# A fused graph-attention kernel: the prologue's order and who splits W

### What is the reference?

```python
Wh = x @ W
s_i, s_j = Wh @ a[:512, 0], Wh @ a[512:, 0]
e = leaky(s_i[:, :, None] + s_j[:, None, :])       # leaky: slope 0.2 below zero
e = where(adj > 0, e, -9e15)
h = einsum('bij,bjf->bif', softmax(e, axis=1), Wh)
out = layernorm(x + leaky(h))
```

### What was edited?

- POOL no longer touches W: ACT writes the high part from W and its scale, DVE the low part (one scalar_tensor_tensor) just behind the first mask. The buffer w_scaled goes.
- DVE first takes all 16 row sums s1, then W's scale and x's largest sum, then s2 of the first four tiles. The other three groups of s2 are taken at the heads of steps l = 10, 14 and 17 (LATER), where all three stood at l = 10.
- The first two tiles of x are loaded for the split before the loop, and x's scale, the split and the transposition of tile 0 move from l = 11 to l = 10, ahead of the first mask; tile 1 stays at l = 12.
- ACT rectifies tiles 0 and 1 ahead of the loop instead of 0 to 3; tiles 2 to 5 follow one to a step in l = 11 to 14 (before: tiles 4 and 5 in l = 11 and 12).

```diff
     FIRST, LAST = 4, STEPS + 4
+    LATER = {STEPS - 6: 1, STEPS - 2: 2, STEPS + 1: 3}
     ALPHA = 0.2
...
         early_lo = prob_lo[:, :, :].bitcast(f32).rearrange("p t (c d) -> p (t c) d", d=D)
-        w_sb, w_scaled, a_sb = early_lo[:, 0:KT, :], early_lo[:, KT:2 * KT, :], early_lo[:, 2 * KT:2 * KT + 2, :]
+        w_sb, a_sb = early_lo[:, 0:KT, :], early_lo[:, KT:KT + 2, :]
         x_first = prob_hi[:, :, :].bitcast(f32).rearrange("p t (c d) -> p (t c) d", d=D)
...
         wtop_spread = sem("wtop_spread")
-        wscaled_done = sem("wscaled_done")
         whi_done = sem("whi_done")
...
+        def x_place(b, l):
+            if (b, l) == (-1, STEPS - SCORE - 1):
+                return 0, 0
+            if (b, l) == (-1, STEPS - SCORE) or not real(b, l, SCORE):
+                return None
+            return place(b, l + SCORE)
         def follows(b):
...
                         ).then_inc(adj_in[k % RING], 16)
-                if real(b, l, TURN):
+                if real(b, l, TURN) and (b, l) not in ((-1, STEPS - TURN), (-1, STEPS - TURN + 1)):
...
                     store(b, e)
-                if real(b, l, SCORE):
-                    turn_x(b, l)
-            def turn_x(b, l):
-                pb_, pt = place(b, l + SCORE)
+                if x_place(b, l):
+                    turn_x(*x_place(b, l))
+            def turn_x(pb_, pt):
                 wait(sp, xlo_done, pb_, STEPS, pt + 1)
...
                              x_rows[0, GT * k:GT * k + GT, :, :].rearrange("t p d -> p t d")).then_inc(xfirst_in[k], 16)
+            for t in range(2):
+                sp.dma_start(x_sb[:, t, :], x_rows[0, t, :, :]).then_inc(x_in[t], 16)
             run(sp, step)
...
-            pool.wait_ge(wtop_part, 6)
-            nc.gpsimd.tensor_scalar(w_scaled, w_sb, wscale, None, ALU.mult).then_inc(wscaled_done, 1)
-            pool.wait_ge(wscaled_done, 1)
-            nc.gpsimd.tensor_copy(w_hi[:, :, :], w_scaled).then_inc(whi_done, 1)
-            pool.wait_ge(whi_done, 1)
-            nc.gpsimd.tensor_tensor(w_lo[:, :, :], w_scaled, w_hi[:, :, :], ALU.subtract).then_inc(wlo_done, 1)
             run(pool, step)
...
-                act.wait_ge(sums_vec, GT + GT * (k + 1))
+                act.wait_ge(sums_vec, GT * (k + 1))
                 for t in range(GT * k, GT * k + GT):
...
                 wait(act, main_done, pb_, IT * STEPS, IT * GT * (pt // GT - 1))
-                if (pb_, pt) == (0, 0):
-                    act.wait_ge(sums_vec, 2 * STEPS)
+                if pb_ == 0 and pt < 2 * GT:
+                    act.wait_ge(sums_vec, STEPS + 2 * pt + 2)
                     act.wait_ge(sums_act, STEPS)
...
-            def split_x(b, l):
-                pb_, pt = place(b, l + SCORE)
+            def split_w():
+                act.wait_ge(wtop_part, 6)
+                nc.scalar.activation(w_hi[:, :, :], w_sb, ACT.Copy, scale=wscale).then_inc(whi_done, 1)
+            def split_x(pb_, pt):
                 wait(act, x_in[pt % 2], pb_, 16 * STEPS // 2, 16 * (pt // 2 + 1))
...
                 soon = b < 0 and l < STEPS
-                if real(b, l, SCORE) and soon:
-                    split_x(b, l)
+                due = x_place(b, l)
+                if due and soon:
+                    split_x(*due)
                 if real(b, l, SCORE):
                     exponential(b, l)
-                    if not soon:
-                        split_x(b, l)
+                    if due and not soon:
+                        split_x(*due)
                 pb_, pt = place(b, l + RECT)
-                if upfront(pb_, pt + GT - 1) and not first_group(pb_, pt + GT - 1):
-                    rectify(pb_, pt + GT - 1)
+                if upfront(pb_, pt + 1) and pt > 0:
+                    rectify(pb_, pt + 1)
                 if real(b, l, RECT) and not upfront(pb_, pt):
...
             sum_first(2)
-            for k in range(1, GROUPS):
-                diagonals_first(k)
-                take_spread_first(k - 1)
-            take_spread_first(GROUPS - 1)
+            diagonals_first(1)
+            take_spread_first(0)
+            sum_first(3)
+            diagonals_first(2)
+            take_spread_first(1)
+            diagonals_first(3)
+            take_spread_first(2)
+            diagonal_of_max(0)
+            take_spread_first(3)
             rectify(0, 0)
+            split_w()
             rectify(0, 1)
-            sum_first(GROUPS - 1)
-            diagonal_of_max(0)
-            rectify(0, 2)
-            rectify(0, 3)
             run(act, step)
...
                 wait(dve, unscale_done, b, 1, 0)
+                if b == 0:
+                    dve.wait_ge(rect_done, 1)
                 nc.vector.reduce_max(xmax, aux[:, 0:P], AX.X).then_inc(spread_read, 1)
...
-            def low_x(b, l):
-                pb_, pt = place(b, l + SCORE)
+            def low_w():
+                dve.wait_ge(whi_done, 1)
+                nc.vector.scalar_tensor_tensor(
+                    out=w_lo[:, :, :], in0=w_sb, scalar=wscale, in1=w_hi[:, :, :],
+                    op0=ALU.mult, op1=ALU.subtract).then_inc(wlo_done, 1)
+            def low_x(pb_, pt):
                 wait(dve, xhi_done, pb_, STEPS, pt + 1)
...
-                if b < 0 and l == STEPS - TURN:
-                    for k in range(1, GROUPS):
-                        later_s2(k)
-                    largest_sum(0)
+                if b < 0 and l in LATER:
+                    later_s2(LATER[l])
+                if b < 0 and l == STEPS - SCORE - 1:
+                    scales(0)
+                    low_x(0, 0)
                 if real(b, l, SCORE):
...
                 if b < 0 and l == STEPS - SCORE:
-                    scales(0)
+                    low_w()
                 rows(l - 1, IT - 1)
...
                 if real(b, l, SCORE):
-                    low_x(b, l)
+                    if x_place(b, l):
+                        low_x(*x_place(b, l))
                     invert(b, l)
...
             dve.wait_ge(wa_done, 1)
-            done = sums_first((0,), 0, 0)
+            done = 0
+            for k in range(GROUPS):
+                done = sums_first((0,), k, done)
+            largest_w()
+            largest_sum(0)
             dve.wait_ge(wa_done, 2)
-            done = sums_first((1,), 0, done)
-            dve.wait_ge(sums_vec, done)
-            nc.vector.tensor_copy(s2[:, 0:GT], s2_next[:, 0:GT]).then_inc(s2_first, 1)
-            largest_w()
-            for k in range(1, GROUPS):
-                done = sums_first((0,), k, done)
+            later_s2(0)
             run(dve, step)
```

### What did one profiled run look like?

The page is one execution under the profiler, slowest core; times in us unless marked ns, Lnnn a source line. Parts: engine busy times, 40 slices in busy tenths (PEclk is TensorE's granted clock), DMA queues, the critical chain, the costliest instruction groups (busy, mean ns, idle before and its releaser), DMA issues.

```text
span 1858.3 us, 23955 instructions
## 1 busy us (share of the span) xinstructions
PE 1719.6 (93%) x7766; PEld 760.1 (41%) x7766; DVE 1596.0 (86%) x2437; ACT 1180.7 (64%) x1467; POOL 436.2 (23%) x401
## 2 busy tenths in 40 slices
PE   2599998999989999899998999989998999989997
PEld 0244443444434444344443444434443444434443
DVE  8869989898888988889798997979979899898656
ACT  4877655765667755677566766576665666557532
POOL 3001124120241203412034020431114211241007
PEclk9999999999999999999999999999999999999999
DMA  6997777786787778887777777778677777788414
GB/s 197 272 242 194 193 193 218 215 218 171 212 218 227 194 187 215 215 213 207 188 205 216 224 203 181 222 199 224 186 208 210 212 218 188 193 229 209 107 34 159
DMA packets 613805, 372.30 MB, mean 200 GB/s; under 512 B 416432, under 2 KB 547504, under 8 KB 613680
## 3 DMA queue, kind: packets, MB, share of 16 engines
q1 hardware_dynamic: 613680, 370.76, 74.4%
HBM read 236.45 MB, written 33.55 MB: 145 GB/s over the span
## 4 chain that ended last, share of the span: by engine, by line
issue 33%; PE 24%; DVE 17%; POOL 15%; DMA 5%; SPq 4%; ACT 0%; DVEq 0%; POOLq 0%; ACTq 0%
POOL acc L418 8%; PE main L683 6%; PE main L685 6%; PE main L684 6%; PE proj L662 5%; POOL vareps L423 5%; DMA x_ring<-in_x 4%; DVE prob_lo L872 3%; DVE acc L922 3%; DVE junk_d L776 2%; DVE score L861 2%; SPq L304 2%; DVE x_parts L909 1%; DVE mask L901 1%; POOL part_of L402 1%
## 5 line engine op out<-in xcount | busy, mean ns | idle before, releaser
L683 PE MATMUL main<-val_hi,prob_hi 128*128 128x512 f16 x2032 | 778.9, 383 | 58.9 <-ACT acc L553 50.8
L684 PE MATMUL main<-val_lo,prob_hi 128*128 128x512 f16 x2032 | 777.7, 383 | 0.0
L685 PE MATMUL main<-val_hi,prob_lo 128*128 128x512 f16 x2032 | 777.3, 383 | 0.0
L505 ACT ACTIVATE score<-si,s 128x2048 f32<-128x2048 f32 x124 | 247.3, 1995 | 173.1 <-DVE prob_lo L872 173.1
L662 PE MATMUL proj<-w_hi,xt 128*128 128x512 f16 x1024 | 326.9, 381 | 13.5 <-DMA xt<-x_parts 13.5
L683 PEld LDWEIGHTS main<-val_hi,prob_hi 128*128 128x128 f16 x2032 | 200.2, 99 | 316.8 <-ACT acc L553 60.9
L922 DVE TENSOR_TENSOR acc<-main,acc 128x512 f32<-128x512 f32 x384 | 260.9, 679 | 67.4 <-PE main L685 66.9
L872 DVE TENSOR_TENSOR prob_lo<-score,prob_hi 128x2048 f16<-128x2048 f32 x124 | 290.3, 2341 | 15.2 <-ACT prob_hi L529 15.2
L685 PEld LDWEIGHTS main<-val_hi,prob_lo 128*128 128x128 f16 x2032 | 200.4, 99 | 244.9 <-issue 8.8
L684 PEld LDWEIGHTS main<-val_lo,prob_hi 128*128 128x128 f16 x2032 | 200.4, 99 | 232.9 <-issue 7.7
L861 DVE CUSTOM_DVE_ANT_0 score<-mask_t,score 128x2048 f32<-128x2048 bf16 x124 | 286.2, 2308 | 0.0
(11 more groups left out here) (94 smaller groups left out, 1276.6 us busy)
## 6 DMA issues: line engine op xcount, KB each, us to landing
adj_sb<-in_adj SPq DMA_DIRECT2D x256, 512.0 KB, 4.7
x_ring<-in_x SPq DMA_DIRECT2D x240, 256.0 KB, 3.7
x_sb<-in_x SPq DMA_DIRECT2D x128, 256.0 KB, 5.2
out_y<-acc SPq DMA_DIRECT2D x28, 768.0 KB, 3.6
out_y<-acc SPq DMA_DIRECT2D x22, 512.0 KB, 3.2
prob_hi<-in_x SPq DMA_DIRECT2D x4, 1024.0 KB, 11.2
mask_t<-mask SPq DMA_TRANSPOSE x256, 3.3
xt<-x_parts SPq DMA_TRANSPOSE x128, 3.3
```

The lines of the kernel that those rows point to most:

```text
L505: nc.scalar.activation(score_of(b, t), si[:, :], ACT.Prelu, bias=s2[:, t:t + 1], alpha=ALPHA).then_inc(rect_done, 1)
L683: nc.tensor.matmul(main[k][:, :], ph, val_hi[:, first + j, :], start=(j == 0), stop=False)
L684: nc.tensor.matmul(main[k][:, :], ph, val_lo[:, first + j, :], start=False, stop=False)
L685: last = nc.tensor.matmul(main[k][:, :], pl, val_hi[:, first + j, :], start=False, stop=(j == GT - 1))
```

### How long did it take before?

| what | before |
|---|---|
| median of 3 runs | 1860.71 us (1859.53 to 1861.68) |
| profiled execution | 1860.07 us, span 1858.3 us |
| PE busy over the span | 1719.6 us (93%) |
| DVE, ACT, POOL busy | 1596.0 (86%), 1180.7 (64%), 436.2 us (23%) |
| granted PE clock | 0.987 of full |
| POOL on W: scale, high part, low part (L430, L432, L434) | 6.43, 2.33, 4.38 us, from 22.08 to 35.37 us |
| DVE L786, one row sum, undisturbed | 0.69 us (one every 0.62 us) |
| ACT L505, one rectify | 1.995 us mean |
| DVE L861, first mask added | starts at 50.23 us |
| PE L694, first attention matmul | starts at 69.14 us |

### Faster or slower?

New time over old: 0.9973, so close to no change.

| what | before | after |
|---|---|---|
| median | 1860.71 us (7 runs, 1859.53 to 1865.54) | 1856.02 us (7 runs, 1853.08 to 1857.67) |
| ratio, with its 95% interval | 1 | 0.9973 (0.9962 to 0.9983) |
| span of the profiled execution | 1858.3 us | 1855.3 us |
| granted PE clock, mean | 0.987 | 0.973 |

What follows compares the result with a forecast made beforehand. DVE was taken to set the pace until PE is full, PE having no gap from 100 us. Tile 2's mask 10.8 us earlier, less 2.7 (s2) and about 1.8 (rectifying): net 6.3 us, 1854.4 us, range 1850.5 to 1858.2.

Steps and rivals of the forecast that it cites:

- 9.0 us of DVE's stalls go: Prologue, DVE: three row sums slowed while POOL works on W lose 7.3 and 1.7 us, together 9.0 us, which go.
- W's low part: Work added to DVE before the mask of tile 2: some 2.3 us, judged by the length of a mask.
- A wait of 3.6 us for x's first split: New DVE wait of about 3.6 us: the split stands on ACT behind a rectify, W's high part and another rectify.
- The mask of tile 2 comes 10.8 us earlier: Early steps on DVE: savings less added work and wait should start the mask of tile 2 10.8 us earlier.
- Two groups of s2: Deferred past the first mask, saving 5.4 us; l = 14 gives back 2.7 us, l = 17 falls under PE's full steps.
- The wait of 2.3 us for x's load goes: Early steps, before the mask of tile 2: the 2.3 us wait for x's load was to disappear.
- the prediction's counter-case: Transfers pace the early steps: early gain given back waiting for masks, 2.7 us s2 loss remains, 1863.4 us; chance of slower 0.05.
- Rectifying in l = 13 and 14 costs 1.8 us: Steps l = 13 and 14: about 1.8 us of the gain go back because ACT now also rectifies there.
- What PE's first full step gains, the end gains: From 100 us on PE has no gap, so whatever its first full step gains was to be gained at the end.

### Why was the prediction right, and where it was not?

The main cause of the measured outcome: the kernel became faster because POOL no longer works on W, and only half of what that gives was kept, since the reordering gives the other half back. The gain itself is that DVE no longer stalls: in the kernel before, its row sums lost 9.0 us while POOL worked on W. With W's split moved to ACT and DVE alone, in the old order, the kernel took 1851.05 us against 1861.53 of before (ratio 0.9946, 0.9932 to 0.9959); with the reordering alone and W on POOL it took 1863.25 us (1.0006, 0.9995 to 1.0017); with both, 1856.02 us beside 1860.71 (0.9973, 0.9962 to 0.9983). With W on POOL the cost of the reordering is not clear of noise: its interval there is from 0.9 us faster to 3.2 us slower.

The prediction said 1854.4 us, 6.3 us faster, and 4.7 were measured, inside its range of 1850.5 to 1858.2. Point by point:

- **9.0 us of DVE's stalls go: right.** Three row sums had taken 4.14, 2.36 and 4.53 us while POOL worked on W; in the changed kernel all take 0.7. W's low part, which DVE took over, takes 2.35 us, as forecast. The Trainium skill, page "SBUF — State Buffer", section "SBUF: two separate sides", says that VectorE, in an operation with two SBUF inputs such as these sums, and GpSimd share a pair of SBUF ports by an exclusive lock held for a whole instruction. The traces agree that the one holds up the other: with W back on POOL, 8.2 us of DVE time are lost again, on other operations. They do not show a hold for the whole of it: POOL's first operation is recorded for 6.43 us, and within that time DVE lost 3.45 us once and ran two more sums at 0.68 us each.
- **A wait of 3.6 us for x's first split: right.** It is 3.46 us.
- **The mask of tile 2 comes 10.8 us earlier: too little.** It came 12.76 us earlier. Before, DVE also waited 1.47 us for the exponential of tile 0 and 1.83 us for the high part of its values; after, the first wait is gone and the second is 1.08 us, together 2.2 us, about the difference.
- **Two groups of s2, the row sums that bias each tile's score, go later, 5.4 us, and only 2.7 come back: this is the step that failed.** Both come back. The group at l = 14 delays the mask behind it by 2.71 us. The one at l = 17 was to fall under PE's full steps, but there DVE and ACT still feed PE: the next mask is 2.69 us later, and PE waits 1.50 us for ACT's copies of its results. This wait stands in every kernel here that takes a group at l = 17 (1.27 to 1.50 us) and in none that does not. The deferral also gave less than 5.4 us: with both groups back at l = 10 the first mask came only 2.4 us later, as they then fill most of DVE's wait for x's first split. And the group at l = 14 lengthens a gap of PE to 5.20 us, behind which PE runs at a granted clock of 0.50, the lower of its two levels (1.2 of 2.4 GHz), with matmuls 0.43 us apart; ACT then waits 3.54 us for the projection instead of 1.01, another 2.53 us. The Trainium skill, page "TensorE: Matmul & The Clock Gate", section "What's actually happening", says that the throttled state is the default and that activity lifts it; the trace agrees, with 0.50 behind the empty gap and 1.00 from 82 us on. This term was left at nothing in the prediction. With all groups of s2 back at l = 10 the changed kernel took 1851.88 us (ratio 0.9952, 0.9939 to 0.9965); with 12 idle matmuls in each of two gaps, 1852.51 us (0.9951, 0.9938 to 0.9964). These two intervals overlap that of the whole change at its edge, so the ratios alone would leave a doubt; the traces stand 3.1 and 3.8 us ahead of the whole change at the mask of tile 11.
- **The wait of 2.3 us for x's load goes: half right.** It went at tile 0 and came back at tile 2: the load was issued at 54.52 us, and ACT, now early, waited 2.70 us for it. That step, without its s2 group, took 9.91 us where it took 7.06. In this much the prediction's counter-case, that transfers set the pace of the early steps, came true. The load is not the only cause: with all groups of s2 back at l = 10 ACT does not wait for it, and the step still takes 9.70 us, as PE, behind a gap of 4.66 us, starts its matmuls 0.43 us apart and ACT waits 1.76 us for the projection. In the changed kernel the gap there is 4.39 us and the pace the same, where the kernel before had a gap of 1.72 us and 0.22 us between matmuls. What each cause would cost alone no run shows.
- **Rectifying in l = 13 and 14 costs 1.8 us: too much.** In l = 14 the step grew from 7.06 to 7.83 us; in l = 13 its cost cannot be told from that of the load and of PE's pace.
- **What PE's first full step gains, the end gains: not here.** PE's first full step starts 5.3 us earlier, at 91.57 us instead of 96.83. From there to the mask of tile 11, where the changed kernel is 3.6 us ahead, 1.7 us are lost, and 1.50 of them are PE's wait behind the group of s2 at l = 17. The span is 3.0 us shorter. Without a group at l = 17 the rule holds within a microsecond: with W's split alone the three gains are 8.2, 8.0 and 9.0 us, with all groups of s2 at l = 10 they are 6.7, 6.7 and 6.2. With idle matmuls in PE's gaps they are 9.1, 7.4 and 7.2. With the reordering alone and W on POOL the first full step is 1.7 us late, the mask 3.4 us late and the span only 0.6 longer; why the end is less late stays unexplained.

That the sum was near is luck, as the misses have both signs. At the mask of tile 6 they are 2.0 us more at tile 2 and 1.0 us less for the rectify, against 2.85 us in l = 13, 2.53 for PE's clock and 2.69 for the group at l = 17 that the sum did not hold; 2.4 us of the loss came back between tiles 6 and 11, where PE held up the steps of the kernel before.

### What carries over to other kernels?

When work is deferred out of a prologue, look at the step that it lands in: if its engine sets the pace there, nothing is gained, and the gap that it makes on another engine can cost as much again. Here DVE had 3.46 us of idle wait early on, which would have taken about 3.0 of the 5.4 us that were deferred. A change of two parts is worth trying in its parts: here one alone gave 10.5 us, and both together 4.7.

### What did the runs show of the hardware?

POOL's work also held up operations of DVE with little to read: a copy of 128 x 4 numbers took 1.73 us instead of 0.17 during POOL's cast, and four casts of the mask together 6.36 us instead of 2.49. In the kernel before, DVE lost time once during each of POOL's three operations: 3.45, 1.67 and 3.84 us, where POOL's records last 6.43, 2.33 and 4.38 us.

The granted clock in the records does not always tell PE's pace. From the kernel before, one stretch (its length, then the busy time and instructions of PE, PEld, DVE, ACT and POOL, the granted clock, the DMA share and GB/s), and PE's timeline inside it:

```profile
62.70:67.00 4.30, 4.28 (x11) 1.59 (x12) 3.71 (x5) 4.14 (x5) 0.00 (x0) 1.00 1.02 278
```

```profile
62.72 0.61 PE L662 MATMUL proj<-w_hi,xt 128*128 128x512 f16 x1 [12.29 <-DMA xt<-x_parts]
...
63.12 0.63 PE L662 MATMUL proj<-w_lo,xt 128*128 128x512 f16 x1
...
63.54 1.06 PE L662 MATMUL proj<-w_hi,xt 128*128 128x512 f16 x2
```

The record says 1.00, yet behind 12.29 us of idle time the matmuls start 0.42 us apart, as they do in the changed kernel where it says 0.50, and from 66.82 us on 0.22 apart. The Trainium skill, page "TensorE: Matmul & The Clock Gate", section "Seeing it yourself", says that clock-gate events in traces of trn2 have been seen to be unreliable. So the lower mean clock of the changed kernel is no sign by itself that PE ran slower than before; the spacing of the matmuls is.
